# Causal attention with two heads over the 128 rows and scores in pairs: a two-layer transformer block on one core

## The chip, the cores and the metric

One core of one Trainium2 chip runs the whole program in one launch. The metric is device time in microseconds (us) of one execution, median over runs. Engines: TensorE (PE; PEld are its weight loads), VectorE (DVE), ScalarE (ACT), GpSimd (POOL), and SyncE (SP), whose queue issues most DMAs.

## The reference

Two layers over 2,048 tokens of 256 features: attention and a gated MLP with packed 4-bit weights, then attention and a mixture of experts. The change concerns the first layer's attention, which has 16 heads of 16 features, four batches of 512 tokens and a causal mask:

```python
Q = split_heads(Xn @ Wq + bq); K = split_heads(Xn @ Wk + bk); V = split_heads(Xn @ Wv + bv)
scores = jnp.einsum('bhqd,bhkd->bhqk', Q, K) / jnp.sqrt(jnp.float32(D_HEAD))
causal = jnp.tril(jnp.ones((n_ctx, n_ctx), dtype=bool))
scores = jnp.where(causal, scores, jnp.float32(-jnp.inf))
A = jax.nn.softmax(scores, axis=-1)
AV = jnp.einsum('bhqk,bhkd->bhqd', A, V)
```

## The kernel before

The stages follow each other, each in a block of its own, and a block begins when all engines have left the one before: constants (`make_constants`, L51), projection to Q, K and V (`project_qkv`, L152), attention (`attention`, L367), output projection and MLP, then the same for layer 1 and the experts.

`project_qkv` works on four chunks of 512 tokens. ScalarE rounds Q and K to a high part `hi` (L297), VectorE makes the rest `lo` (L262), and SyncE stores `hi` and `lo` of Q and of K to DRAM (L212) and the values (L215). ScalarE starts a chunk's `hi` only when all stores of the chunk before have landed (L293).

`attention` works on 16 units of four heads and 512 tokens (one batch). For each unit SyncE loads four blocks of 16 rows for Q and four for K (L461, `PARTS_16` L739), so that the parts of a head lie in rows 0 to 63 of a stack: products hi-hi, hi-lo, lo-hi and lo-lo come out of one matmul. The rows from 64 up hold zeros, except two rows from 96 on: the negated row maxima (and the rest of their rounding) in the Q stack, ones in the K stack.

- First pass (`scores_q`, L543): for each query block i of 128 (in the order 2, 1, 0, 3) and each head, a matmul over 96 rows gives scores of width (i+1)*128 (L564), and a bf16 matmul of the identity with `mask_q` adds the causal mask to the last 128 columns (L568). Heads share a PSUM bank where they fit, and there are two banks (`ps_1`). VectorE reduces a bank to row maxima (L701); the matmuls of a bank wait for the reduction before the last one (L558).
- The maxima are negated and split in two (`split_maxima`, L704), transposed by TensorE (L622), copied by ScalarE (L678), and written by two DMAs into the Q stack (L476).
- Second pass (`scores_k`, L572): for each key block j and head a matmul over all 128 rows gives transposed scores less the maxima (L586); ScalarE takes the exponential (L661), GpSimd clears the diagonal block's other half (L535).
- `values` (L590): four heads side by side, 32 columns of the array each, sum exponential times values (L600). The result is copied (L669), transposed (L613) and divided by the row sums (L723, L725).

Each engine's order is written out by hand. On TensorE `body(u)` (L629) mixes the first pass of unit u and u+1 with the second pass of u-1 and the values of u-2 and u-1; an engine never leaves this order, so whatever stands behind a waiting instruction waits with it. On SyncE `body(u)` (L487) issues the loads of unit u+2, then the maxima of u, then the store of unit u-2's output.

Of the kernel before, what the change touches and what calls it, by code (L numbers as in the profile page):

```python
# [13 lines left out]
ALU = mybir.AluOpType  # L14
# [36 lines left out]
def make_constants(nc, x_dram, x_sb, ident, ident_bf, mask_q):  # L51

    with ExitStack() as ctx:
# [11 lines left out]
        @block.gpsimd  # L65
        def _(pool):
            for t in (ident, ident_bf, mask_q):
                pool.memset(t[:, :], 0.0).then_inc(filled, 1)
            pool.wait_ge(filled, 3)
# [4 lines left out]
            pool.affine_select(out=mask_q[:, :], in_=mask_q[:, :], compare_op=ALU.is_ge, fill=NEG, base=0,  # L74
                               pattern=[[-1, P]], channel_multiplier=1).then_inc(shaped, 1)
            pool.wait_ge(shaped, 3)
# [75 lines left out]
def project_qkv(nc, tag, x_sb, ident, w, affine, q_dram, k_dram, v_dram, heads, pitch):  # L152
# [6 lines left out]
    with ExitStack() as ctx:  # L159
# [34 lines left out]
        NQ = 2 * KD  # L194

        @block.sync
        def _(sp):
# [10 lines left out]
            def body(c, more):  # L208
                for j, dst in enumerate((q_dram, k_dram)):
                    sp.wait_ge(lo_done, c * NQ + (j + 1) * KD)  # L210
                    for part, t in enumerate((hi, lo)):
# [7 lines left out]
            sp.wait_ge(qk_stored, 16 * 4 * NCH)  # L219
# [11 lines left out]
        def _(dve):  # L231
# [23 lines left out]
            def body(c, more):  # L255
                if more:
                    norm(c + 1)
                wait(dve, qk_stored, c * 64)
# [20 lines left out]
        def _(act):  # L279
# [10 lines left out]
            def body(c, more):  # L290
                if more:
                    roots(c + 1)
                wait(act, qk_stored, c * 64)  # L293
# [445 lines left out]
PARTS_16 = [(((0, 0), (16, 1), (32, 0), (48, 1)), ((0, 0), (16, 0), (32, 1), (48, 1)))]  # L739
# [1069 lines left out]
def program(nc, a, y):  # L1809

    with ExitStack() as ctx:
# [4 lines left out]
        mask_q = s.sbuf("mask_q", [P, P], BF16)  # L1816
        q_dram = nc.dram_tensor("q_parts", [2, D, T], F32, kind="Internal").ap()
        k_dram = nc.dram_tensor("k_parts", [2, D, T], F32, kind="Internal").ap()
# [3 lines left out]
        make_constants(nc, a["L0_attn_X"], x_sb, ident, ident_bf, mask_q)  # L1822

        for layer, heads, pitch, causal, parts in ((0, 16, 32, True, PARTS_16), (1, 4, 66, False, PARTS_64)):
# [4 lines left out]
            project_qkv(nc, f"qkv{layer}", x_sb, ident, w, affine, q_dram, k_dram, v_dram, heads, pitch)  # L1829
            attention(nc, f"att{layer}", ident, ident_bf, mask_q, q_dram, k_dram, v_dram, att_dram,  # L1830
                      heads, pitch, causal, parts, scale)
# [17 lines left out]

# [34 lines left out]
```

## Time and profile before

| what | us |
|---|---|
| median of 3 runs | 1626.88 (1625.31 to 1629.92) |
| the profiled execution | 1623.53 |
| its span from first to last instruction | 1621.8 |
| TensorE busy, and its weight loads | 1293.8 (80%), 907.9 (56%) |
| VectorE, ScalarE, GpSimd busy | 785.6 (48%), 378.7 (23%), 385.0 (24%) |

A busy TensorE is not one at its peak: the ends of matmuls are modelled, and weight loads between them are counted apart. PEclk is the granted share of TensorE's full clock, 2.4 GHz; the other level is 0.50, 1.2 GHz. The stage in question runs from 99 to 309 us of the span.

### The profile page before, as it was taken

The page shows a single profiled execution, that of the slowest core. Times are in us where ns is not written, and L with a number is a line of the kernel's source. Part 1 is how long each engine was busy: PE and PEld are TensorE (multiplying, and loading weights), DVE is VectorE, ACT ScalarE, POOL GpSimd, SP SyncE. Part 2 cuts the span into 40 slices and gives each one's busy share as a digit, 9 for nine tenths or more (in the row PEclk, how much of TensorE's full clock was granted, in tenths as well). Part 3 has the DMA queues.
Part 4 walks back from the last instruction along what each step waited for, and adds up shares of the span by engine and source line. Part 5 has one row for each costly group of instructions (what it writes and reads, how often), then busy time and mean ns, then how long its engine had stood idle before and what let it go on. Part 6 is the DMA issues. An engine that isn't in the chain of part 4 may idle for free. (4 is left out here: it accounts for less than half of the span.)

```text
span 1621.8 us, 23544 instructions
## 1 busy us (share of the span) xinstructions
PE 1293.8 (80%) x6028; PEld 907.9 (56%) x6028; DVE 785.6 (48%) x2451; ACT 378.7 (23%) x746; POOL 385.0 (24%) x478
## 2 busy tenths in 40 slices
PE   4859999758799999896998546910899999999960
PEld 2435555446688888653554444510667777777740
DVE  6746665277512222163443554400455665556546
ACT  1205454424211112021333121100122222222210
POOL 0042222342200000001000203775233333333320
PEclk9959998879999999998999757965899999999985
DMA  3598886321890000046442201222899999999959
GB/s 114 217 177 114 119 124 93 87 67 57 267 302 1 0 0 0 23 160 195 130 130 66 67 22 43 103 110 96 268 289 298 319 315 298 309 306 321 302 179 325
DMA packets 189717, 260.04 MB, mean 160 GB/s; under 512 B 43887, under 2 KB 119375, under 8 KB 189655
## 3 DMA queue, kind: packets, MB, share of 16 engines
q1 hardware_dynamic: 141847, 190.33, 42.9%
q10 hardware_dynamic: 35568, 34.74, 7.3%
q0 software_dynamic: 12240, 34.23, 5.9%
q8 instruction: 29, 0.48, 0.1%
q14 instruction: 33, 0.27, 0.1%
HBM read 173.11 MB, written 85.78 MB: 160 GB/s over the span
## 5 line engine op out<-in xcount | busy, mean ns | idle before, releaser
L1553 PE MATMUL experts_ps_gu<-experts_wgu,experts_xt 128*128 128x352 f32 x636 | 218.4, 466 | 5.0 <-DMA experts_wgu<-L_ffn_w_gate_up 3.8
L1689 POOL DMA_INDIRECT y_parts<-experts_y,experts_at x159 | 152.8, 961 | 285.3 <-DVE experts_y L1645 282.3
L701 DVE TENSOR_REDUCE att_mx<-att_ps 128x1 f32<-128x512 f32 (+3 forms) x240 | 152.0, 654 | 137.8 <-PE att_ps L568 71.1
L564 PE MATMUL att_ps<-att_ks,att_qs 96*128 96x512 f32 (+4 forms) x384 | 158.5, 479 | 29.9 <-DMA att_ks<-k_parts 27.5
L1574 PE MATMUL experts_ps_y<-experts_wd,experts_ht 96*128 96x256 f32 x636 | 163.9, 380 | 0.0
L1596 ACT ACTIVATE experts_xt<-experts_ps_x 128x256 f32<-128x256 f32 x159 | 61.1, 384 | 413.1 <-PE experts_ps_x L1542 413.1
L661 ACT ACTIVATE att_pt<-att_ps 128x1024 f32<-128x1024 f32 (+3 forms) x160 | 121.9, 766 | 137.3 <-PE att_ps L586 137.1
L1553 PEld LDWEIGHTS experts_ps_gu<-experts_wgu,experts_xt 128*128 128x128 f32 x636 | 121.1, 192 | 50.0 <-DMA experts_wgu<-L_ffn_w_gate_up 4.2
L564 PEld LDWEIGHTS att_ps<-att_ks,att_qs 96*128 96x128 f32 (+1 forms) x384 | 79.5, 210 | 94.2 <-issue 62.5
L1542 PE MATMUL experts_ps_x<-all_ident,experts_x 128*128 128x128 f32 x318 | 64.6, 285 | 72.0 <-DMA experts_x<-x_sorted 72.0
L1383 POOL DMA_INDIRECT x_sorted<-all_rows,moe_slots x96 | 96.8, 1008 | 93.2 <-DVE moe_slots L1376 64.2
L586 PE MATMUL att_ps<-att_qs,att_ks 128*128 128x512 f32 (+3 forms) x384 | 110.2, 384 | 9.3 <-DMA att_qs<-att_neg_t 8.2
L1574 PEld LDWEIGHTS experts_ps_y<-experts_wd,experts_ht 96*128 96x128 f32 x636 | 109.9, 193 | 8.8
L600 PE MATMUL att_ps_o<-att_pt,att_vs 128*32 128x512 f32 (+4 forms) x640 | 113.5, 481 | 0.5 <-POOL att_pt L535 0.5
L1031 PE MATMUL mlp_ps_y<-mlp_w_down,mlp_inner 128*128 128x256 f32 x512 | 112.4, 382 | 0.8 <-DVE mlp_inner L949 0.8
L1031 PEld LDWEIGHTS mlp_ps_y<-mlp_w_down,mlp_inner 128*128 128x128 f32 x512 | 97.8, 192 | 14.9 <-DVE mlp_inner L949 1.3
L949 DVE TENSOR_TENSOR mlp_inner<-mlp_gs,mlp_ps_u 128x512 f32<-128x512 f32 x64 | 43.8, 687 | 98.6 <-PE mlp_ps_u L1021 93.9
L1542 PEld LDWEIGHTS experts_ps_x<-all_ident,experts_x 128*128 128x128 f32 x318 | 50.5, 201 | 73.0 <-DVE experts_hid L1674 72.3
L1655 DVE SCALAR_TENSOR_TENSOR experts_placed<-experts_x,experts_owner,experts_part 128x6 f32<-128x6 f32 x159 | 35.4, 222 | 107.3 <-DMA y_parts<-experts_y,experts_at 105.8
L535 POOL TENSOR_SCALAR_AFFINE_SELECT att_pt<-att_pt 128x256 f32<-128x256 f32 x128 | 52.1, 408 | 147.5 <-ACT att_pt L661 147.2
L1563 PEld LDWEIGHTS experts_ps_h<-all_ident,experts_hid 128*96 128x96 f32 x318 | 49.1, 172 | 64.9 <-DVE experts_hid L1630 41.4
L1638 DVE COPY experts_ht<-experts_ps_h 96x256 f32<-96x256 f32 x159 | 66.9, 421 | 35.5 <-issue 20.6
(202 smaller groups left out, 2050.8 us busy)
## 6 DMA issues: line engine op xcount, KB each, us to landing
experts_wgu<-L_ffn_w_gate_up SPq DMA_DIRECT2D x159, 352.0 KB, 5.2
experts_wd<-L_ffn_w_down SPq DMA_DIRECT2D x159, 176.0 KB
experts_x<-x_sorted ACTq DMA_DIRECT2D x159, 136.0 KB, 5.1
x_sorted<-mlp_w_empty SPq DMA_DIRECT2D x26, 816.0 KB, 10.6
att_qs<-q_parts SPq DMA_DIRECT2D x112, 128.0 KB, 3.4
att_ks<-k_parts SPq DMA_DIRECT2D x112, 128.0 KB, 5.2
combine_got<-y_parts ACTq DMA_DIRECT2D x24, 512.0 KB, 9.5
q_parts<-qkv_hi SPq DMA_DIRECT2D x8, 512.0 KB, 2.9
```

The costliest lines, as they stand in the source:

```text
L564: ins = pe.matmul(out, qs[a][z][0:rows_a, h, i * P:(i + 1) * P], ks[a][z][0:rows_a, h, 0:width(i)], start=a == 0, stop=a == last_part and ...
L586: ins = pe.matmul(out, ks[a][z][:, h, jj * P:(jj + 1) * P], qs[a][z][:, h, off(jj):S], start=a == 0, stop=a == last_part)
L600: ins = pe.matmul(ps_o[h * pitch:(h + 1) * pitch, off(j):S], vs[z][:, j, h * pitch:(h + 1) * pitch], pt[:, j * hu + h, 0:S - off(j)], star ...
L661: act.activation(pt[:, 2 * n:2 * n + 2, 0:w], ps_2[:, n % 2, :, 0:w], ACT.Exp, scale=scale).then_inc(exp_done, 1)
L701: dve.tensor_reduce(mx[:, hs[0]:hs[-1] + 1, i], ps_1[:, (u.c * ng + g) % 2, 0:len(hs) * width(i)] .rearrange("p (h w) -> p h w", h=len(hs) ...
L1031: ins = pe.matmul(ps_y[:, i % 2, 0:D], inner[0:r, m, i * P:(i + 1) * P], w_down(m), start=m == 0, stop=m == nm - 1)
L1383: pool.indirect_dma_start(out=self.dram[:, :], out_offset=bass.IndirectOffsetOnAxis(ap=self.slots[:, k, i:i + 1], axis=0), in_=self.rows[: ...
L1542: ins = pe.transpose(ps_x[:, k * P:(k + 1) * P], x[u.slot][:, k:D:KD], ident[:, :])
L1553: ins = pe.matmul(ps_gu[:, u.bank, 0:2 * FE], xt[:, u.bank, k, :], wgu[u.slot][:, k, :], start=k == 0, stop=k == KD - 1)
L1574: ins = pe.matmul(ps_y[:, u.bank, 0:D], ht[u.c % 2][:, k, :], wd[u.slot][:, k, :], start=k == 0, stop=k == 1)
L1638: dve.tensor_copy(ht[u.c % 2][:, :, :], ps_h[0:FPAD, 0:2 * P].rearrange("p (k t) -> p k t", k=2))\
L1689: pool.indirect_dma_start(out=parts_dram[:, :], out_offset=bass.IndirectOffsetOnAxis(ap=at[u.slot][:, 0:1], axis=0), in_=y[u.slot][:, :], ...
```

## The change

The first layer gets an attention of its own, `causal_attention`; layer 1 keeps `attention`, with DRAM tensors of its own.

- A unit still has four heads. Two of them lie in one stack over the 128 rows: head m in rows m*64 to m*64+47 (three blocks of 16: Q parts hi, hi, lo and K parts hi, lo, hi), with the maxima in the two rows behind them and ones there in K. The index r says which of two such pairs lies in which half of the stack's free dimension. The host permutes the columns of Wq and Wk so that the stored order fits, and the projection stores three parts of Q and three of K.
- The matmuls of both passes come in pairs, m = 0 and 1, over rows 0 to 47 and 64 to 111 (0 to 49 and 64 to 113 in the second pass), each into its own PSUM bank. `ps_1` has three banks, and the transposes of maxima and output use one of them instead of the tensor `ps_tr`.
- Masks: for the blocks 3 and 2 (`NARROW`) a 128-column mask matmul for either bank behind the pair; for the blocks 1 and 0 (`WIDE`) a mask over the whole width of the bank, 512 or 256 columns, ahead of two pairs.
- The maxima go to the stack by four DMAs instead of two, and VectorE splits them by two operations for either m. K stacks are set to 1.0 by GpSimd whole, and a unit's first load waits for that. VectorE's loop is written out, without a loop instruction.

```diff
+Q_PARTS, K_PARTS = (0, 0, 1), (0, 1, 0)
+WIDE = (1, 0)
+NARROW = (3, 2)
...
+        ps_1 = s.psum("ps_1", [P, 3, S])
+        ps_2 = s.psum("ps_2", [P, 2, 2, S])
...
+            def load(u):
+                z = u.slot
+                b, g = u.turn, u.c % SLOTS
+                if not u.plus(-SLOTS).exists():
+                    sp.wait_ge(ones_set[z], 1)
+                for dram, stack in ((q_dram, qs), (k_dram, ks)):
+                    for m in range(2):
+                        head = g * hu % of_block + m
+                        src = dram[g * hu // of_block].rearrange("a (d x) t -> (a d) x t", x=of_block)
+                        sp.dma_start(stack[z][m * half:m * half + of_parts, :, :].bitcast(F32),
+                                     src[:, head:head + 3:2, bass.ds(b * S, S)]).then_inc(qk_loaded[z], 16)
...
+                ready()
+                w = width(i)
+                each = (r,) if i >= 2 else (0, 1)
+                outs = [ps_1[:, bank_of(place + m), 0:len(each) * w] for m in range(2)]
+                if i in WIDE:
+                    for m in range(2):
+                        pe.matmul(outs[m], ident_bf[:, :], masks(i), start=True, stop=False)
+                for a, r in enumerate(each):
+                    for m in range(2):
+                        at = slice(m * half, m * half + of_parts)
+                        ins = pe.matmul(outs[m][:, a * w:(a + 1) * w], qs[z][at, r, i * P:(i + 1) * P],
+                                        ks[z][at, r, 0:w], start=i not in WIDE,
+                                        stop=i not in NARROW and (i not in WIDE or a == len(each) - 1))
+                if i in NARROW:
+                    for m in range(2):
+                        ins = pe.matmul(outs[m][:, i * P:(i + 1) * P], ident_bf[:, :], mask_q[:, 0, 0:P],
+                                        start=False, stop=True)
+                ins.then_inc(s1_done, 1)
...
+                for m in range(2):
+                    at = slice(m * half, m * half + depth)
+                    ins = pe.matmul(ps_2[:, n % 2, m, 0:S - off(j)], ks[z][at, r, j * P:(j + 1) * P],
+                                    qs[z][at, r, off(j):S], start=True, stop=True)
+                ins.then_inc(s2_done, 1)
...
+                scores_q(u, 3, 0, 0, maxima(8))
+                scores_k(v, 0, 0)
+                values(t, 2)
+                scores_q(u, 3, 1, 2, maxima_and_output(9))
+                scores_k(v, 0, 1)
+                scores_q(w, 2, 0, 4, maxima(11))
+                scores_k(v, 1, 0)
+                values(t, 3)
+                scores_q(w, 2, 1, 6, maxima(13))
+                scores_k(v, 1, 1)
+                turn_maxima(u, maxima(14))
+                scores_q(w, 1, 0, 10, maxima_and_copy(16))
+                scores_k(v, 2, 0)
+                values(v, 0)
+                scores_k(v, 2, 1)
+                scores_q(w, 0, 0, 12, maxima(17))
+                scores_k(v, 3, 0)
+                turn_output(t, before_output)
+                values(v, 1)
+                scores_k(v, 3, 1)
```

In `scores_q(u, i, r, place, ready)` i is the query block, `place` sets the two banks (place and place + 1, modulo 3), and `maxima(n)` waits until n of the reductions, twelve per unit, are done, counted from the start of unit u's.

TensorE's order from the first pass of block 3 to the turning of the maxima, first before (`att_ks`, `att_qs`: the stacks; L564 first pass, L568 mask, L586 second pass, L600 values, L622 turning):

```order
L564 MATMUL att_ps<-att_ks_2,att_qs_2 128x384
L568 MATMUL att_ps<-all_mask_q,all_ident_bf 128x128
L564 MATMUL att_ps<-att_ks_2,att_qs_2 128x384
L568 MATMUL att_ps<-all_mask_q,all_ident_bf 128x128
...
L586 MATMUL att_ps<-att_qs_0,att_ks_0 128x384 x2
...
L600 MATMUL att_ps_o<-att_pt,att_vs 32x128 x4
```

and the same place in the change (L943 first pass, L948 narrow and L939 wide mask, L969 second pass, L983 values, L1002 turning):

```order
L943 MATMUL att_ps<-att_ks,att_qs 128x384 x2
L948 MATMUL att_ps<-all_mask_q,all_ident_bf 128x128 x2
L969 MATMUL att_ps<-att_qs,att_ks 128x384 x2
L983 MATMUL att_ps_o<-att_pt,att_vs 32x128 x4
L943 MATMUL att_ps<-att_ks,att_qs 128x384 x2
L948 MATMUL att_ps<-all_mask_q,all_ident_bf 128x128 x2
L969 MATMUL att_ps<-att_qs,att_ks 128x384 x2
L1002 MATMUL att_ps<-all_ident,att_neg 32x128
L939 MATMUL att_ps<-all_mask_q,all_ident_bf 128x512 x2
L943 MATMUL att_ps<-att_ks,att_qs 128x256 x4
L969 MATMUL att_ps<-att_qs,att_ks 128x256 x2
L983 MATMUL att_ps_o<-att_pt,att_vs 32x512 x4
```

The two heads of a bank pair now stand together with both masks behind them, and block 1's masks, 512 columns wide, stand ahead of its four matmuls and ahead of the 512-column values.

SyncE's queue at the projection's first chunk and at the first loads of the attention, before:

```order
L212 DMA q_parts<-qkv_hi 128x2x512
L212 DMA q_parts<-qkv_lo 128x2x512
L212 DMA k_parts<-qkv_hi 128x2x512
L212 DMA k_parts<-qkv_lo 128x2x512
L215 DMA v<-qkv_vs 128x4x512
...
L461 DMA att_qs_0<-q_parts 16x4x512 x4
L461 DMA att_ks_0<-k_parts 16x4x512 x4
...
L476 DMA att_qs_0<-att_neg_t 1x16x128 x2
```

and in the change:

```order
L221 DMA q_parts<-qkv_hi 128x2x512 x2
L221 DMA q_parts<-qkv_lo 128x2x512
L221 DMA k_parts<-qkv_hi 128x2x512
L221 DMA k_parts<-qkv_lo 128x2x512
L221 DMA k_parts<-qkv_hi 128x2x512
L227 DMA v<-qkv_vs 128x4x512
...
L852 DMA att_qs<-q_parts 48x2x512 x2
L852 DMA att_ks<-k_parts 48x2x512 x2
...
L869 DMA att_qs<-att_neg_t 1x8x128 x4
```

Six stores stand where four stood, four loads of 48 rows where eight of 16 stood, and four issues for the maxima where two stood.

## Rows read from the trace of the kernel before

**Rows 1.** Busy us by stretch: length, engines (instructions), granted clock, DMA share, GB/s.
```profile
99.00:309.00 210.00, 201.33 (x1360) 116.06 (x1360) 124.17 (x240) 101.08 (x161) 59.99 (x133) 0.92 0.73 105
```

**Rows 2.** TensorE's timeline, one unit: start, us, engine, line, operands, count [idle before].
```profile
203.39 0.64 PE L600 MATMUL att_ps_o<-att_pt,att_vs 128*32 128x256 f32 x8
...
204.29 0.23 PE L568 MATMUL att_ps<-all_mask_q,all_ident_bf 128*128 128x128 bf16 x1
...
204.66 0.23 PE L568 MATMUL att_ps<-all_mask_q,all_ident_bf 128*128 128x128 bf16 x1
204.70 0.71 PE L586 MATMUL att_ps<-att_qs,att_ks 128*128 128x512 f32 x2
205.31 0.44 PE L564 MATMUL att_ps<-att_ks,att_qs 96*128 96x384 f32 x1
...
209.36 1.06 PE L600 MATMUL att_ps_o<-att_pt,att_vs 128*32 128x512 f32 x8
...
212.12 0.62 PE L613 MATMUL att_ps_tr<-all_ident,att_osb 128*128 128x128 f32 x4
...
213.45 0.44 PE L586 MATMUL att_ps<-att_qs,att_ks 128*128 128x128 f32 x2
...
215.06 0.64 PE L600 MATMUL att_ps_o<-att_pt,att_vs 128*32 128x256 f32 x8
```

**Rows 3.** Timeline of TensorE: the second pass of units 0 and 14 begins.
```profile
118.75 1.22 PE L586 MATMUL att_ps<-att_qs,att_ks 128*128 128x512 f32 x2 [0.70 <-DMA att_qs<-att_neg_t]
...
289.84 0.71 PE L586 MATMUL att_ps<-att_qs,att_ks 128*128 128x512 f32 x2
```

**Rows 4.** Timeline of TensorE around the fall of its clock (unit 12).
```profile
262.65 0.73 PE L586 MATMUL att_ps<-att_qs,att_ks 128*128 128x512 f32 x2 [1.38 <-DMA att_qs<-att_neg_t]
263.31 0.92 PE L600 MATMUL att_ps_o<-att_pt,att_vs 128*32 128x256 f32 x8
...
272.60 1.62 PE L600 MATMUL att_ps_o<-att_pt,att_vs 128*32 128x512 f32 x8
```

**Rows 5.** Busy time by stretch: at the stage's start, and behind unit 12's wait.
```profile
104.00:112.00 8.00, 7.24 (x25) 4.60 (x24) 5.64 (x11) 0.00 (x0) 2.98 (x2) 0.50 1.12 150
...
263.60:273.70 10.10, 10.10 (x49) 5.41 (x41) 4.54 (x9) 4.72 (x7) 1.73 (x5) 0.50 0.71 108
```

**Rows 6.** Timeline of VectorE in the unit of rows 2.
```profile
204.56 1.29 DVE L701 TENSOR_REDUCE att_mx<-att_ps 128x1 f32<-128x512 f32 x2 [1.90 <-PE att_ps L568]
...
206.55 2.19 DVE L701 TENSOR_REDUCE att_mx<-att_ps 128x1 f32<-128x384 f32 x4 [0.18 <-PE att_ps L568]
```

**Rows 7.** Timeline of ScalarE in the same unit.
```profile
208.59 0.81 ACT L661 ACTIVATE att_pt<-att_ps 128x768 f32<-128x768 f32 x1 [0.35 <-PE att_ps L586]
209.55 0.27 ACT L678 ACTIVATE att_neg_t<-att_ps_tr 32x128 f32<-32x128 f32 x1 [0.15 <-PE att_ps_tr L622]
```

**Rows 8.** Timeline of SyncE's queue: the DMAs of the negated maxima.
```profile
209.84 1.16 SPq L476 DMA_DIRECT2D att_qs<-att_neg_t  x2
```

**Rows 9.** Busy time by stretch: the first chunk's stores, the first unit's loads.
```profile
37.00:45.00 8.00, 6.80 (x27) 4.16 (x26) 6.13 (x23) 1.23 (x2) 0.00 (x0) 1.00 1.03 379
91.00:97.00 6.00, 0.00 (x0) 0.00 (x0) 2.00 (x2) 0.00 (x0) 5.88 (x4) 0.50 1.09 133
```

**Rows 10.** Timelines around the projection's end: ScalarE, SyncE's queue.
```profile
76.10 1.27 ACT L297 ACTIVATE qkv_hi<-qkv_ps_qk,qkv_bqk 128x512 fp32r<-128x512 f32 x2 [6.46 <-DMA k_parts<-qkv_lo]
...
84.06 0.37 SPq L215 DMA_DIRECT2D v<-qkv_vs  x1
...
88.97 1.75 SPq L461 DMA_DIRECT2D att_qs<-q_parts  x4
```

**Rows 11.** Timeline of GpSimd in the first stage and at the attention's start.
```profile
2.02 0.29 POOL L74 TENSOR_SCALAR_AFFINE_SELECT all_mask_q<-all_mask_q 128x128 bf16<-128x128 bf16 x1
9.87 1.81 POOL L225 MEMSET qkv_vs<- 128x2048 f32 x1 [7.56 <-POOLq L53]
...
92.47 1.80 POOL L509 MEMSET att_ks<- 64x2048 f32 x1
```

More of the change, by code:

```diff
@@ L66, in _ @@
         def _(pool):
-            for t in (ident, ident_bf, mask_q):
+            for t in (ident, ident_bf):
                 pool.memset(t[:, :], 0.0).then_inc(filled, 1)
-            pool.wait_ge(filled, 3)
+            pool.memset(mask_q[:, :, :], 0.0).then_inc(filled, 1)
+            pool.memset(mask_wide[:, :], 0.0).then_inc(filled, 1)
+            pool.wait_ge(filled, 4)
             for t in (ident, ident_bf):
@@ L72, in _ @@
                                    pattern=[[-1, P]], channel_multiplier=1).then_inc(shaped, 1)
-            pool.affine_select(out=mask_q[:, :], in_=mask_q[:, :], compare_op=ALU.is_ge, fill=NEG, base=0,
+            for n, width in enumerate((P, 2 * P, 4 * P)):
+                for a in range(0, S, width):
+                    diagonal = mask_q[:, n, a + width - P:a + width]
+                    pool.affine_select(out=diagonal, in_=diagonal, compare_op=ALU.is_ge, fill=NEG, base=0,
+                                       pattern=[[-1, P]], channel_multiplier=1).then_inc(shaped, 1)
+            diagonal = mask_wide[:, S - P:S]
+            pool.affine_select(out=diagonal, in_=diagonal, compare_op=ALU.is_ge, fill=NEG, base=0,
                                pattern=[[-1, P]], channel_multiplier=1).then_inc(shaped, 1)
-            pool.wait_ge(shaped, 3)
+            pool.wait_ge(shaped, 2 + 4 + 2 + 1 + 1)
 def wait(eng, sem, n):
@@ L194, in project_qkv @@
         NQ = 2 * KD
+        n_stores = sum(len(parts) for parts in stacked) if stacked else 4
         @block.sync
@@ L257, in body @@
                     norm(c + 1)
-                wait(dve, qk_stored, c * 64)
+                wait(dve, qk_stored, c * 16 * n_stores)
                 for n in range(NQ):
@@ L1828, in program @@
             scale = (D // heads) ** -0.5 if layer == 0 else SCALE_1
-            project_qkv(nc, f"qkv{layer}", x_sb, ident, w, affine, q_dram, k_dram, v_dram, heads, pitch)
-            attention(nc, f"att{layer}", ident, ident_bf, mask_q, q_dram, k_dram, v_dram, att_dram,
-                      heads, pitch, causal, parts, scale)
+            project_qkv(nc, f"qkv{layer}", x_sb, ident, w, affine, q_dram, k_dram, v_dram, heads, pitch,
+                        stacked)
+            if layer == 0:
+                causal_attention(nc, "att0", ident, ident_bf, mask_q, mask_wide, q_dram, k_dram, v_dram, att_dram,
+                                 heads, pitch, scale)
+            else:
+                attention(nc, "att1", ident, ident_bf, None, q_dram, k_dram, v_dram, att_dram, heads, pitch, False,
+                          PARTS_64, scale)
             if layer == 1:
```

312 lines of the change are left out of this document (301 added, 11 removed).

## The prediction

> **What bounds the kernel now.** I read the table of busy time by stretch first. From 99 to 309 us the kernel does nothing but the first layer's attention, and in these 210 us TensorE is busy for 201.3, VectorE for 124.2, ScalarE for 101.1 [rows 1]; the change lies in this stage and in the projection ahead of it. Next I read TensorE's own timeline of one unit at a granted clock of 1.00 [rows 2]. The same 256-column value product starts at 203.39 and again at 215.06: one undisturbed unit takes 11.67 us. Two 512-column score matmuls of the second pass start 0.61 apart from what follows (204.70 to 205.31), so one takes 0.305 us, of which 0.213 are 512 columns at 2.4 GHz and 0.09 the weights. By that sum 384, 256 and 128 columns take 0.25, 0.20 and 0.145. A mask adds some 0.05: it starts at 204.66 and the next matmul at 204.70. A unit has 16 matmuls per pass, four of each width: 4 x 0.90 = 3.6 us for either pass and 16 x 0.05 = 0.8 for the masks. What is left of 11.67, that is 3.7 us, are the value products and transposes.
>
> The run has more than the undisturbed unit: from the second pass of unit 0 at 118.75 to that of unit 14 at 289.84 there are 14 units, so 12.22 us on average [rows 3]. The difference is waits for the negated maxima's DMA, and one fall of the clock: unit 12's second pass waited 1.38 us [rows 4], and from 263.6 to 273.7 the granted clock was 0.50, the 1.2 GHz level, though TensorE was busy for all of those 10.1 us [rows 5].
>
> **What side by side is worth.** The old value products run on four bands of 32 columns; eight instructions of 512 columns end 1.06 us after the first starts from 209.36 on [rows 2], where eight in a row would need 8 x 0.305 = 2.4. So small matmuls in different parts of the array do overlap on this chip. The new score matmuls use two bands of rows, 0 to 63 and 64 to 127, with 48 and 50 rows in each. No row shows that split. Its bounds are a full overlap (a pair costs one matmul) and none; I take full overlap, since the column bands are the nearest row. Then either pass costs 1.8 us instead of 3.6. The masks become 8 narrow ones (0.4) and 4 wide ones: two of 512 columns and two of 256, 0.21 and 0.11 each without a slow weight load, 0.64. TensorE's work falls from 11.67 to 3.6 + 1.04 + 3.7 = 8.3 us per unit.
>
> **Why the unit does not become 8.3.** The first pass now fills two PSUM banks at a time out of three, and a pair may start only when VectorE has reduced what held its banks. VectorE has 12 reductions: eight as before, two of 2x256, and two of 256 columns for the one of 4x128. The 512-column ones take 0.69 and follow each other 0.60 apart (two in 1.29), the 384-column ones 0.55 [rows 6]. A reduction starts 0.27 after the mask's start that ends its bank (mask of 204.29 [rows 2], reduction of 204.56). With t = 0 at block 3's first pair:
> - Pair 0.31, masks 0.1, 0.27 until VectorE starts, 0.69 for the first bank: the second pair of block 3 starts at 1.4.
> - Its first bank is reduced by 2.75; block 2's first pair starts at 2.8. TensorE's own queue (second-pass pair, 256-column values, pair) ends at 2.1: 0.7 idle.
> - VectorE finishes block 3 at 3.35, and then splits the maxima. That took 0.70 (from 205.85 to 206.55, [rows 6]) and now has two more small operations, 0.85. Block 2's first reduction ends at 4.75, its second pair starts at 4.8. TensorE has 1.0 idle.
> - Block 1 needs all four banks of block 2, at 6.4. It also waits for the copy of the turned maxima, which shares its bank and stands behind a 0.81 exponential on ScalarE (that ran 208.59 to 209.40, the copy 0.27 from 209.55, [rows 7]): 6.7. TensorE has 1.1 idle.
> - Block 1 takes two wide masks and two pairs, 0.85; behind it, in TensorE's order, stand a second-pass pair, the 512-column values (1.0) and another pair: block 0 starts at 9.0, with its maxima ready earlier.
> - Block 0, a pair, the output's transposes with the 384-column values (1.33, from 212.12 to 213.45, [rows 2]) and a pair: the next unit at **11.15 us**.
>
> So the full clock gives 11.15 per unit against 12.22: 14 x 1.07 = 15 us less. The transfer of the negated maxima is four issues now, at 1.16/2 = 0.58 each [rows 8], so 2.3 us instead of 1.16; it starts at 6.7 and must land by 11.5, and the loads ahead of it are 768 KB instead of 1,024 KB per unit, which at the 133 GB/s of these loads [rows 9] is 2 us less queue. I cost it at nothing; if that cover were gone, all units would grow by what is missing, some 1 us.
>
> **The clock.** A unit now holds about 2.8 us of idle TensorE, most of it in one stretch between 2.1 and 6.7, where it works for some 1.8 of 4.6 us. One wait of 1.38 us in a unit that otherwise had none was followed by 10.1 us at 1.2 GHz [rows 4, 5]. And at the start of the stage, where only first-pass scores run, the clock was 0.50 though TensorE was busy for 7.24 of 8 us [rows 5]. What the lower level costs: from the start of the 256-column values to that of the 512-column values took 209.36 - 203.39 = 5.97 at full clock and 272.60 - 263.31 = 9.29 at the lower level [rows 2, 4], a factor of 1.56. TensorE's 8.3 us become 12.9; of the idle 2.8 some 2.2 stay, since VectorE keeps its speed: 15.1 per unit. I expect the clock to fall in the idle stretch of nearly every unit, and to rise in the dense half behind it: half the time at either level, (11.15 + 15.1) / 2 = **13.1 us** per unit. The Trainium skill has this case (TensorE: Matmul & The Clock Gate, A second HAM failure mode: psum-queue depth-cycling): a kernel that cycles through PSUM banks idles briefly so often that its clock swings between both levels. The trace agrees as far as it goes, with one fall of 10.1 us; by the undisturbed unit alone the sum would be rival 1's 1615, by this rule the forecast's.
>
> **Around the stage.** The projection stores six parts per chunk instead of four. Four of 512 KB and 1 MB of values move at 379 GB/s [rows 9], so two more take 2.8 us. They hide in the first two chunks; before the last one ScalarE waited 6.46 us for these stores [rows 10], so 2.8 us come on top there; and behind the last chunk (its last store is issued at 84.06, the attention's first load at 88.97 [rows 10]) between 0 and 2.8; I take 2.1, since little but stores is left there: +4.9. Then the attention's first load now waits for a GpSimd memset of half the 1.80 us one [rows 11], +1.0, and moves 768 KB: 1.9 to 3.8 us less. Sum +2. The first units' scores go from hand-off to hand-off at the low clock as before, +1. The eight added masks on GpSimd in the first stage (0.29 each) hide behind its 7.56 us of idle time [rows 11]. Layer 1 is not touched.
>
> **Sum.** 14 x (13.1 - 12.22) = +12.3, +3 around it: +15, against the profiled execution's own 1623.53, which is 3.35 below the median of the runs shown. On the median: 1626.9 + 15 = **1642 us**. A measurement of this kernel can tell 0.3%, 4.9 us.
>
> **Rivals.**
> 1. *The clock holds at 2.4 GHz.* Then 14 x 1.07 = -15, +3: 1615, faster. It decides at whether the idle stretch of a unit is too short to bring the clock down. For it: a pause of the size of each single one (0.7, 1.0, 1.1) is below the 1.38 of [rows 4]. Against: three lie within 4.6 us. If each of the six hand-offs is 0.1 quicker the units reach 10.55: 1607.
> 2. *It stays at 1.2 GHz throughout*, as in the stage's first 20 us. 14 x 2.9 = +40, the last two units +2, +3: 1672.
> 3. *The pairs don't overlap.* Then both passes keep 7.2 us, TensorE 11.9 with the masks, and the hand-offs add some 0.6: 12.5 per unit, +4, +3: 1634.
> 4. *Changing between row bands and the whole array costs time.* The passage from 512-column scores to values shows none: 0.305 per score matmul with or without it. Taking up to 0.1 for 12 changes on the chain, 12.3 per unit and a steady clock: 1631. The Trainium skill says (TensorEngine Tiling, Key Properties) that changing the tiling mode drains TensorE; no run here shows the cost for row bands.
>
> **How the numbers follow.** Forecast 0.40, with its own range 1630 to 1655 (a quarter to three quarters of the time at the low level); rival 1 0.34, rival 2 0.12, rival 3 0.08, rival 4 0.06. Faster by over 0.3%: rival 1 and a little of 4, 0.36. Within: 0.09, from the forecast's lower edge and rivals 3 and 4. Slower: 0.55. The range of 1606 to 1670 takes in rival 1 nearly whole, the forecast, rivals 3 and 4, and the lower half of rival 2.
>
> **What would show it.** Right: first-pass matmuls in pairs that start together; second pass 0.31 per 512-column pair; TensorE idle on VectorE's reductions ahead of blocks 2 and 1; a granted clock that changes several times between 125 and 300 us. Wrong: a clock of 1.00 there with a unit near 11 us (rival 1), pairs in a row of 0.6 (rival 3), or gaps at the masks that no semaphore explains (rival 4). The stage's first matmul should start some 2 us later.

## The result, and the profile after

The change makes the kernel slower: 1666.21 us (median of 10 runs, 1659.81 to 1676.93) against 1630.18 (10 runs, 1611.63 to 1637.03) on the same chip, a ratio of 1.0241 with a 95% interval of 1.0204 to 1.0279. The profiled execution took 1652.61 us, 13.6 less than its median; its span is 1650.9 us, 29.1 more than before's; the medians differ by 36.0.

Below, "the stage" runs from the first first-pass matmul to the end of the attention's last transposes (in e7 and e8 below it begins with the mask ahead of that matmul). It took 209.2 us before (99.28 to 307.84 + 0.66) and takes 239.0 now (100.86 to 339.19 + 0.66), 29.8 more. The rest of the program drifts: from one profile of this study to another TensorE's part of the experts, from its first matmul to its last, took 428.0 to 448.8 us with nothing changed in it. So the runs are compared by the stage and by one unit of it, and the ratios of the times stand beside these.

Before, first and last matmul of the stage, in TensorE's timeline (start, us, engine, line, operands, count [idle before]):

```profile
99.28 0.66 PE L564 MATMUL att_ps<-att_ks,att_qs 96*128 96x384 f32 x1 [15.98 <-DMA att_ks<-k_parts]
...
307.84 0.66 PE L613 MATMUL att_ps_tr<-all_ident,att_osb 128*128 128x128 f32 x4 [0.72 <-ACT att_osb L669]
```

After, the first busy line of the page:

```profile
PE 1290.9 (78%) x5964; PEld 871.0 (53%) x5964; DVE 782.6 (47%) x2497; ACT 378.2 (23%) x746; POOL 374.1 (23%) x480
```

TensorE's busy time is what it was (1293.8 before), although the first layer's score matmuls now run two beside each other. The stretches of the stage say why. After, busy time by stretch (length, PE, PEld, DVE, ACT, POOL with their instructions, granted clock, DMA share, GB/s):

```profile
125.00:152.00 27.00, 24.88 (x114) 9.04 (x114) 12.10 (x28) 10.05 (x16) 5.15 (x13) 0.50 0.23 49
206.40:216.60 10.20, 8.23 (x70) 3.87 (x67) 6.66 (x16) 5.67 (x9) 2.67 (x7) 1.00 0.50 116
216.80:220.00 3.20, 3.20 (x16) 0.91 (x14) 1.29 (x2) 0.60 (x1) 0.41 (x1) 0.50 0.02 5
200.00:300.00 100.00, 84.41 (x580) 34.88 (x582) 57.53 (x130) 45.91 (x74) 23.66 (x58) 0.87 0.39 89
```

Before, it rose at 124 us and stood at 1.00 until unit 12's wait [rows 4]; the same view of before:

```profile
120.00:263.00 143.00, 139.13 (x1000) 80.54 (x999) 92.28 (x178) 74.91 (x119) 39.17 (x96) 0.99 0.83 120
```

Now it is 0.50, the 1.2 GHz level, until 152 us, and then it changes twice in every unit: some 10.2 us at 1.00 and 3.4 us at 0.50, from 192.8 to 315.6 us without an exception. Where in a unit it falls, TensorE's timeline shows. After, one unit from block 3's first pair to the next (columns as above):

```profile
209.14 0.45 PE L943 MATMUL att_ps<-att_ks,att_qs 48*128 48x512 f32 x2
209.53 0.28 PE L948 MATMUL att_ps<-all_mask_q,all_ident_bf 128*128 128x128 bf16 x2
209.74 0.50 PE L969 MATMUL att_ps<-att_qs,att_ks 50*128 50x512 f32 x2
210.18 0.64 PE L983 MATMUL att_ps_o<-att_pt,att_vs 128*32 128x256 f32 x8
210.74 0.50 PE L943 MATMUL att_ps<-att_ks,att_qs 48*128 48x512 f32 x2
211.18 0.28 PE L948 MATMUL att_ps<-all_mask_q,all_ident_bf 128*128 128x128 bf16 x2
211.39 0.51 PE L969 MATMUL att_ps<-att_qs,att_ks 50*128 50x512 f32 x2
212.25 0.44 PE L943 MATMUL att_ps<-att_ks,att_qs 48*128 48x384 f32 x2 [0.35 <-DVE att_mx L1110]
...
214.33 0.44 PE L943 MATMUL att_ps<-att_ks,att_qs 48*128 48x384 f32 x2 [0.70 <-DVE att_mx L1110]
...
216.50 0.90 PE L939 MATMUL att_ps<-all_mask_q,all_ident_bf 128*128 128x512 bf16 x2 [0.93 <-ACT att_neg_t L1082]
...
218.27 1.93 PE L983 MATMUL att_ps_o<-att_pt,att_vs 128*32 128x512 f32 x8
...
220.45 0.39 PE L939 MATMUL att_ps<-all_mask_q,all_ident_bf 128*128 128x256 bf16 x2
...
222.78 0.45 PE L943 MATMUL att_ps<-att_ks,att_qs 48*128 48x512 f32 x2
```

A unit is 222.78 - 209.14 = 13.64 us. It has three waits, ahead of block 2's two pairs and of block 1's masks, 0.35 + 0.70 + 0.93 = 1.98 us in all. Behind the third one the clock is at 0.50, and what then runs is the unit's longest piece of streaming: the 512-column values take 1.93 us, where they took 1.06 [rows 2]. Behind 3.4 us at 0.50, in which TensorE did not wait, the clock is up again.

The units at the start are longer still. After, where the second passes of units 0, 1, 2 and 14 begin (answering to [rows 3]):

```profile
122.82 0.79 PE L969 MATMUL att_ps<-att_qs,att_ks 50*128 50x512 f32 x2
...
138.60 0.79 PE L969 MATMUL att_ps<-att_qs,att_ks 50*128 50x512 f32 x2
...
154.56 0.49 PE L969 MATMUL att_ps<-att_qs,att_ks 50*128 50x512 f32 x2
...
319.02 0.50 PE L969 MATMUL att_ps<-att_qs,att_ks 50*128 50x512 f32 x2
```

Units 0 and 1 took 15.78 and 15.96 us, at 1.2 GHz but for the last 2.8 us of unit 1. All 14 took 196.20 us, 14.01 on average, against 171.09 and 12.22 before: 25.1 of the 29.1 us.

### The profile page after: what moved, and what is told of

The parts are those of the page before. It is cut to its first block and busy times, and to the rows that moved or that the text cites. A ratio compares the mean times of both kernels' runs of the same rounds, so it can differ in the third digit from the quotient of the medians.

```text
span 1650.9 us, 23343 instructions
## 1 busy us (share of the span) xinstructions
PE 1290.9 (78%) x5964; PEld 871.0 (53%) x5964; DVE 782.6 (47%) x2497; ACT 378.2 (23%) x746; POOL 374.1 (23%) x480
## 5 line engine op out<-in xcount | busy, mean ns | idle before, releaser
L1110 DVE TENSOR_REDUCE att_mx<-att_ps 128x1 f32<-128x384 f32 (+2 forms) x192 | 106.7, 597 | 111.1 <-PE att_ps L943 62.0
L1065 ACT ACTIVATE att_pt<-att_ps 128x1024 f32<-128x1024 f32 (+3 forms) x128 | 89.6, 705 | 120.8 <-PE att_ps L969 120.8
L1452 PEld LDWEIGHTS mlp_ps_y<-mlp_w_down,mlp_inner 128*128 128x128 f32 x512 | 98.0, 192 | 15.1 <-DVE mlp_inner L1370 1.3
L943 PE MATMUL att_ps<-att_ks,att_qs 48*128 48x384 f32 (+3 forms) x256 | 53.8, 463 | 36.7 <-DMA att_ks<-k_parts 18.7
L1409 ACT ACTIVATE mlp_gs<-mlp_ps_g 128x512 f32<-128x512 f32 x64 | 37.5, 595 | 182.1 <-PE mlp_ps_g L1442 182.1
L2066 DVE TENSOR_SCALAR experts_y<-experts_ps_y,experts_share 128x256 f32<-128x256 f32 x159 | 75.6, 475 | 1.1 <-PE experts_ps_y L1995 1.0
L713 DVE TENSOR_REDUCE att_mx<-att_ps 128x1 f32<-128x512 f32 x64 | 44.0, 691 | 64.6 <-PE att_ps L576 64.4
## 6 DMA issues: line engine op xcount, KB each, us to landing
experts_wd<-L_ffn_w_down SPq DMA_DIRECT2D x159, 176.0 KB
```

The costliest lines, as they stand in the source:

```text
L943: ins = pe.matmul(outs[m][:, a * w:(a + 1) * w], qs[z][at, r, i * P:(i + 1) * P], ks[z][at, r, 0:w], start=i not in WIDE, stop=i not in NA ...
L1065: act.activation(pt[:, 2 * n:2 * n + 2, 0:w], ps_2[:, n % 2, :, 0:w], ACT.Exp, scale=scale).then_inc(exp_done, 1)
L1110: ins = dve.tensor_reduce(out, bank.rearrange("p (h w) -> p h w", w=w), AX_X, ALU.max)
L1452: ins = pe.matmul(ps_y[:, i % 2, 0:D], inner[0:r, m, i * P:(i + 1) * P], w_down(m), start=m == 0, stop=m == nm - 1)
L2066: dve.tensor_scalar(y[u.slot][:, :], ps_y[:, u.bank, 0:D], share[u.slot][:, 0:1], None, ALU.mult)\
```

## The experiments

All runs start from the changed kernel. What was measured, unit by unit, is in one table: a unit's mean from the turning of unit 3's maxima to that of unit 13's, the granted clock and TensorE's busy share over these ten units, the stage, the median (of 10 executions for the change, e5, e6 and e9, 8 for e1, 4 for the others) and its ratio, with the 95% interval, to the kernel before as it was measured beside that run.

| run | unit | clock | busy | stage | median | ratio to before |
|---|---|---|---|---|---|---|
| before | 12.39 | 0.96 | 97% | 209.2 | 1624.35 to 1630.18 | 1 |
| the change | 13.72 | 0.86 | 86% | 239.0 | 1666.21 | 1.0241 (1.0204 to 1.0279) |
| e1 fillers | 12.10 | 1.00 | 97% | 215.2 | 1641.84 | 1.0092 (1.0059 to 1.0126) |
| e2 values early | 12.58 | 0.91 | 87% | 221.0 | 1647.26 | 1.0128 (1.0080 to 1.0177) |
| e3 split later | 15.36 | 0.67 | 92% | 260.7 | 1683.19 | 1.0378 (1.0318 to 1.0438) |
| e4 no masks | 13.71 | 0.61 | 84% | 228.8 | 1651.41 | 1.0155 (1.0105 to 1.0204) |
| e5 early + fillers | 11.54 | 1.00 | 95% | 207.8 | 1628.79 | 1.0032 (0.9993 to 1.0072) |
| e6 no masks, early + fillers | 10.07 | 1.00 | 87% | 177.8 | 1613.49 | 0.9906 (0.9868 to 0.9944) |
| e7 wide masks | 14.67 | 0.85 | 83% | 258.1 | 1687.42 | 1.0356 (1.0266 to 1.0446) |
| e8 wide masks, early | 14.20 | 0.83 | 86% | 244.2 | 1666.64 | 1.0242 (1.0167 to 1.0316) |
| e9 early, later + fillers | 11.17 | 1.00 | 96% | 204.2 | 1623.89 | 0.9975 (0.9940 to 1.0011) |
| e10 no masks, early, later + fillers | 9.64 | 0.98 | 89% | 176.0 | 1604.73 | 0.9836 (0.9778 to 0.9893) |
| e11 no masks, early | 13.33 | 0.64 | 85% | 223.6 | 1649.98 | 1.0143 (1.0092 to 1.0194) |
| e12 = e10, warmed up | 9.51 | 1.00 | 89% | 172.3 | 1597.11 | 0.9816 (0.9759 to 0.9874) |

**e1: work that nobody needs, in the waits.**

```diff
+            def fill_idle(u, n, bank, count):
+                if not u.exists():
+                    return
+                wait(pe, max_done, maxima_before(u, n))
+                for _ in range(count):
+                    pe.matmul(ps_1[:, bank, :], ident_bf[:, :], mask_q[:, 2, :], start=True, stop=True)
...
+                fill_idle(u, 10, 1, 1)
                 scores_q(w, 2, 0, 4, maxima(11))
...
+                fill_idle(u, 12, 0, 2)
                 scores_q(w, 2, 1, 6, maxima(13))
...
+                fill_idle(u, 15, 0, 3)
                 scores_q(w, 1, 0, 10, maxima_and_copy(16))
```

> Six mask matmuls of 512 columns, whose result nobody reads, stand in TensorE's three waits of a unit (one ahead of block 2's first pair, two ahead of its second, three ahead of block 1), each in a bank that is free by then. Theory A (the idle stretch brings the clock down, and the lower level costs some 1.5 of a unit's 13.64 us): the granted clock stays at 1.00 once it is there, a unit takes 12.1 to 12.4 us though TensorE has more to do, and the execution ends 18 to 30 us earlier, at 1620 to 1633. Theory B (hand-offs between TensorE and VectorE alone set the unit, the clock is a bystander): a unit stays at 13.6 to 14.0 and the time at 1650 to 1658.

The clock stays at 1.00 and the unit is 12.08 us (216.49 - 204.41). e1, busy time by stretch, and TensorE's timeline from one unit's last fillers (L1012) to the next one's:

```profile
140.00:300.00 160.00, 156.00 (x1152) 64.47 (x1150) 105.01 (x240) 84.00 (x134) 43.67 (x107) 1.00 0.42 90
```

```profile
204.41 0.82 PE L1012 MATMUL att_ps<-all_mask_q,all_ident_bf 128*128 128x512 bf16 x3
205.27 0.59 PE L939 MATMUL att_ps<-all_mask_q,all_ident_bf 128*128 128x512 bf16 x2
...
209.99 0.45 PE L943 MATMUL att_ps<-att_ks,att_qs 48*128 48x512 f32 x2
...
216.49 0.82 PE L1012 MATMUL att_ps<-all_mask_q,all_ident_bf 128*128 128x512 bf16 x3
```

Theory A holds for the clock and the unit: six matmuls more per unit, and it is 1.56 us shorter. All of it lies behind the third wait, where the change's clock falls to 0.50. From block 1's masks to the next unit's first pair e1 takes 209.99 - 205.27 = 4.72 us and the change 222.78 - 216.50 = 6.28; the rest of the unit, in which the three waits stand, takes 7.36 in both. So the fillers neither lengthened nor shortened a hand-off. The stage falls by 23.8 us; the median, at 1641.84, stays 9 above the expected range; in e1's profile the experts' part took 439.9 us, against 428.0 in the change's. What the hand-offs and the pairs cost at full clock is 12.08, hardly less than before's 12.22 with its one fall of the clock.

**e2: real work in the longest wait.**

```diff
+                values(v, 0)
                 scores_q(w, 1, 0, 10, maxima_and_copy(16))
                 scores_k(v, 2, 0)
-                values(v, 0)
```

> The 512-column values are moved ahead of block 1's masks, into the wait of 0.93 us that ends on the copy of the maxima. Theory A (clock): real work of 1.06 us fills the longest wait; 0.35 and 0.70 are left, the clock holds at 1.00, a unit takes about 11.3 us (12.1 less most of 0.93), and the time is 1605 to 1620, faster than before. If the clock still falls once a unit, 12.7 us and about 1632. Theory B (the chain of reductions from bank to bank sets the unit, whatever TensorE does between): 13.4 to 13.9, 1645 to 1655.

The undisturbed unit is 11.70 us, but the clock still falls, in about two units of three, which then take 12.8 to 13.1. A wait of 0.55 is new: block 0's masks now come before block 1's maxima are reduced (in e2 at 208.94 us). The mean unit, 12.58, is near theory A's second case and far from theory B's 13.4 to 13.9. The time is no help: 1647.26 is 15 above the 1632 of A's second case and inside B's range.

**e3: one hand-off shortened.**

```diff
-                split_maxima(u)
                 maxima(w, 2, 0, 4)
+                split_maxima(u)
```

(with two buffers of `mx` by turns)

> VectorE reduces block 2's first pair before it splits the maxima (with two buffers of maxima by turns), so block 2's second pair no longer waits for the split. Theory A: the wait of 0.70 ahead of that pair goes to about 0; whether the clock still falls then is open, since 0.35 and 0.93 or a little more are left: 11.4 to 11.6 per unit and about 1615 if it holds, 12.9 and 1636 if it falls as now. Theory C (the wait only moves): the maxima are turned 0.5 to 0.7 later, block 1 waits for their copy by as much more, and the unit keeps its 13.6 us: 1648 to 1655.

By its stage, 260.7 us, it is the slowest of all; its clock was 0.67 on average. e3, TensorE's timeline in a unit at 1.00, and busy time by stretch right behind it:

```profile
220.23 0.44 PE L943 MATMUL att_ps<-att_ks,att_qs 48*128 48x384 f32 x2 [0.35 <-DVE att_mx L1110]
...
221.55 0.44 PE L943 MATMUL att_ps<-att_ks,att_qs 48*128 48x384 f32 x2
...
222.96 0.28 PE L1002 MATMUL att_ps<-all_ident,att_neg 128*32 128x128 f32 x1 [0.37 <-DVE att_neg L1130]
223.99 0.61 PE L939 MATMUL att_ps<-all_mask_q,all_ident_bf 128*128 128x512 bf16 x2 [0.76 <-DVE att_mx L1110]
```

```profile
224.50:240.00 15.50, 15.44 (x79) 6.41 (x78) 7.01 (x17) 5.31 (x8) 2.86 (x7) 0.50 0.28 61
```

The wait ahead of block 2's second pair is gone, as theory A said; 0.37 of it went to the turning, and block 1's wait is 0.76 instead of 0.93. With 0.35 ahead of block 2 the unit waits 1.48 us instead of 1.98, and still the clock does worse: units of 13.3 and 17.4 us alternate. Neither forecast has the time. The last row is the one to remember: TensorE was busy for 15.44 of 15.50 us, waited for nobody, and the clock stayed at 0.50. So it is not waits alone that keep it down: here it stayed down while TensorE did not wait. A busy share in a profile is no full account of TensorE's work, though, since the ends of matmuls are modelled.

**e4: no masks in the first pass.**

```diff
-WIDE = (1, 0)
-NARROW = (3, 2)
+WIDE = ()
+NARROW = ()
```

(with `start` and `stop` True for each score matmul, and VectorE's plain reduction kept)

> All mask matmuls of the first pass are left out, so that a row's maximum is taken over its unmasked scores too (the diagonal is still cleared behind the exponentials). Theory D (each change between row bands and the whole array costs about 0.1 us, since a pair's weights aren't loaded before the array is empty): a first-pass pair and the second-pass pair behind it follow each other at 0.33 instead of the 0.60 that a pair with masks takes now, and at full clock a unit falls from 12.1 to 10.5 to 11; TensorE has less to do, so the clock falls as now or more: 11.5 to 12.5 in all, 1617 to 1633. Without a cost of changes: pair and next pair at 0.43, the masks' own 0.22 per pair gone and no more.

Theory D holds. e4, TensorE's timeline at full clock, a first-pass pair and the second-pass pair behind it:

```profile
256.94 0.50 PE L943 MATMUL att_ps<-att_ks,att_qs 48*128 48x512 f32 x2
257.28 0.40 PE L969 MATMUL att_ps<-att_qs,att_ks 50*128 50x512 f32 x2
```

They follow at 0.34; in the change the second-pass pair starts 0.65 behind (211.39 - 210.74), of which 0.21 are the masks. But the clock was at 0.61 on average, so the mean unit was 13.71, level with the change's 13.72 and above the 11.5 to 12.5 that I gave: less work, and no time saved per unit. The stage is 10.2 us shorter all the same, since its first units are (10.49 and 11.53 where the change has 13.23 and 16.99, from one turning to the next). The time, 1651.41, is 18 above my range.

**e5 and e6: e2 with fillers, with and without masks.**

```diff
+                fill_idle(u, 10, 1, 1)
                 scores_q(w, 2, 0, 4, maxima(11))
...
+                fill_idle(u, 12, 0, 2)
                 scores_q(w, 2, 1, 6, maxima(13))
...
+                values(v, 0)
                 scores_q(w, 1, 0, 10, maxima_and_copy(16))
                 scores_k(v, 2, 0)
-                values(v, 0)
                 scores_k(v, 2, 1)
+                fill_idle(u, 15, 0, 2)
                 scores_q(w, 0, 0, 12, maxima(17))
```

> The values moved early as in the second run, and unread mask matmuls of 512 columns in the waits that this leaves: one ahead of block 2's first pair, two ahead of its second, two ahead of block 0. Theory A (the clock is lost to the lack of columns in the waits, and the second run only lacked these): the granted clock stays at 1.00 and every unit takes 11.7 to 11.9 us, as the second run's undisturbed units did (11.70); the stage then takes 209 to 212 us from its first to its last matmul, against 209.2 before and 215.2 with the first run's fillers, and the time is within 0.5% of before. Theory B: as the second run, 12.4 on average and 221 us.

> The same without the masks of the first pass (a row's maximum is taken over its unmasked scores too; the diagonal is still cleared behind the exponentials). The fillers stand beside the hand-offs, the masks stood on them. Theory A with D (changes between row bands and the whole array cost 0.1 each): the clock stays at 1.00, pairs follow pairs at 0.33, and a unit takes 10.4 to 10.9 us: the stage 190 to 198, the time 10 to 18 us below before. If the clock falls: 12 to 13 per unit and a stage of 215 to 225.

In both the clock holds at 1.00, as theory A said. e5's unit is 11.54, 0.16 below its range, its stage of 207.8 us is level with before, and so is its time. e6 is 10.07 per unit, 0.3 to 0.8 below what I expected, its stage 12 us below, and it is the first version that beats the kernel before, by 0.9%. It leaves out the masks, which the kernel before has: there they cost some 0.8 us of a unit by the prediction's reading, an estimate. No run takes them out of the kernel before, so how much of this gain, and of e10's, the pairs have is not shown.

**e7 and e8: wide masks for all blocks, without and with the values early.**

```diff
-WIDE = (1, 0)
-NARROW = (3, 2)
+WIDE = (3, 2, 1, 0)
+NARROW = ()
```

> The blocks 3 and 2 too get their masks over the bank's whole width, ahead of the pair, instead of 128 columns behind it. A unit streams 2,560 mask columns more (1.07 us at full clock), on the hand-offs, not in the waits; and a first-pass pair is followed by the second-pass pair at once. Theory A: more columns in the thin stretch keep the clock up in most units; by rows 0.22 more mask ahead of a 512 pair on each hand-off, less 0.1 for the change saved: 12.2 to 12.6 per unit, a stage of 216 to 224 against 239.0, and 1632 to 1640. Theory B (hand-offs alone): each of four hand-offs is 0.1 to 0.3 longer, 14.2 to 14.8 per unit, 1660 or more.

> Wide masks for all blocks and the values moved early. Theory A: no wait of 0.93 is left and the masks bring columns: the clock stays at 1.00, 11.7 to 12.2 per unit, a stage of 209 to 216, a time within 0.5% of before. If the clock falls as in the second run: 12.5 to 13 and a stage of 222 or more.

Both theories of e7 miss something. Units that ran at 1.00 took 12.8 us, since the masks stand on the hand-offs: more than A's 12.2 to 12.6. And more mask columns there did not hold the clock, 0.85; the mean of 14.67 lies in B's range, but not for B's reason. e8 likewise: 12.25 in its best unit, 13.75 to 13.85 in most. At 1.00 the wider masks on the hand-offs made the unit 0.7 us longer than e1's 12.08; e1's 3,072 unread columns, which stand in waits, lengthened no hand-off.

**e9 and e10: e5 and e6 with the maxima split later** (e3's edit; the two fillers ahead of block 2's second pair go, one stands ahead of the turning, `fill_idle(u, 14, 2, 1)`).

> With the masks: values moved early, maxima split later (as in the third run), and unread mask matmuls in what is left: one ahead of block 2's first pair, one ahead of the turning, two ahead of block 0. Theory A (the third run lost to the clock alone; the shorter hand-off itself is a gain): the clock stays at 1.00 and a unit takes 10.8 to 11.0 us (11.52 of the fifth run less the wait of some 0.6 ahead of block 2's second pair), the stage 197 to 202 us, the time 1615 to 1622. Theory C (the wait only moves, behind the turning): 11.4 to 11.6 and 206 to 209.

> The same without the masks of the first pass (a row's maximum is taken over its unmasked scores too). Theory A: 10.05 of the sixth run less 0.6, 9.3 to 9.6 per unit at 1.00, a stage of 166 to 172 us, and a time some 8 us below the sixth run's 1613. Theory C: 9.9 to 10.1, 176 to 179.

With the clock held, e3's shorter hand-off is a gain: 11.17 instead of 11.54 and 9.43 in e10's undisturbed units instead of 10.05. With masks it lies between the two theories, 0.4 of the 0.6 kept, and so does e9's stage. e9, the best version that keeps the masks, can't be told from before. e10 is 1.6% faster, though its clock fell at 229 us, which made one unit 11.0; its unit is near theory A's range, its stage of 176.0 us is 4 above it and at the edge of theory C's.

**e11: e6 without its fillers** (the diff of e6 less the three `fill_idle`).

> The sixth run without its fillers: no masks of the first pass, values early, nothing added. Theory A (the fillers' columns are what holds the clock): TensorE has less to do than in any other version, the clock falls to 0.50 in most units, 11.5 to 13.5 per unit, a stage of 200 to 222 us against 177.8. Rival: with the longest wait filled and the masks off the hand-offs the clock holds by itself: 9.9 to 10.1 per unit and 178.

e6 and e11, busy time by stretch, the same 75 us of either:

```profile
200.00:275.00 75.00, 64.62 (x537) 27.45 (x542) 52.00 (x118) 47.56 (x77) 24.74 (x61) 1.00 0.41 86
```

```profile
200.00:275.00 75.00, 62.89 (x384) 27.26 (x382) 45.09 (x102) 34.91 (x58) 17.91 (x44) 0.64 0.39 92
```

Five unread matmuls per unit are all that differs, and they are worth 3.26 us per unit and 45.8 us of the stage: 223.6 without, 177.8 with them. Theory A holds; the unit is within its range, the stage 1.6 us beyond it. That they act through the clock shows in the one unit that e11 ran almost wholly at 1.00: it took 10.33 us from turning to turning, near e6's 10.07, where its units at 0.62 took 13.65. e11, TensorE's timeline and busy time by stretch there:

```profile
272.48 0.27 PE L1002 MATMUL att_ps<-all_ident,att_neg 128*32 128x128 f32 x1
...
282.81 0.39 PE L1002 MATMUL att_ps<-all_ident,att_neg 128*32 128x128 f32 x1
```

```profile
272.50:281.50 9.00, 7.03 (x67) 3.17 (x65) 7.14 (x17) 5.87 (x10) 2.88 (x8) 1.00 0.48 109
```

**e12: e10 with a warm-up** (the fillers are doubled up to unit 0, these 14 too, so that 28 and two of block 2's stand ahead of the first scores).

```diff
+                if isinstance(u.n, int) and u.n == -1:
+                    fill_idle(u, 0, 1, 14)
```

> The tenth run with 14 unread mask matmuls of 512 columns ahead of the stage's first scores, while the first loads are under way, and double fillers up to unit 0. Theory A (the stage's start is at 1.2 GHz because TensorE stands idle while it waits for the loads, and the first units pay for it): the clock is at 1.00 by 105 us instead of 127, and the stage is 3 to 6 us shorter than the tenth run's. Rival (the first units wait for VectorE's reductions and the clock there costs nothing): within 1 us of it.

e12, TensorE's timeline at the stage's start, and busy time by stretch behind it:

```profile
95.27 8.61 PE L1013 MATMUL att_ps<-all_mask_q,all_ident_bf 128*128 128x512 bf16 x29 [11.65 <-PEq L167]
103.81 0.44 PE L943 MATMUL att_ps<-att_ks,att_qs 48*128 48x384 f32 x2
```

```profile
101.00:109.00 8.00, 6.14 (x32) 2.48 (x30) 3.98 (x8) 0.00 (x0) 0.00 (x0) 1.00 1.11 227
111.00:125.00 14.00, 10.52 (x37) 4.45 (x36) 10.23 (x25) 4.80 (x6) 1.22 (x3) 0.50 0.39 77
```

The clock rose by 101 us, but the scores began 3.0 us later than e10's (100.84), and from 111 to 127 us the clock was at 0.50 again. From the first scores the stage is 3.7 us shorter, within theory A's 3 to 6, but it ends at 276.1 against 276.9. So nothing is shown for a warm-up: the medians' intervals overlap, and e10 had a fall of the clock that e12 had not. That the units' start pays for the low clock stays open.

## Why the prediction was right, and where its sizes were off

The direction, the mechanism and the wide range of 1606 to 1670 held. The size did not: 1642 was 24 us short of the median, which lies above the forecast's own range of 1630 to 1655 and nearer to the second rival's 1672. The working gave +15; the profiles differ by 29.1 and the medians by 36.0. Two errors also partly hide each other: the hand-offs were costed 0.93 us per unit too short (step 2), the clock 0.39 too dear (step 3), so that 13.1 came nearer to 13.64 than either term deserved.

1. **Pairs overlap: right, but a pair costs more than one matmul.** Both matmuls of a pair lie in one row of 0.45 to 0.51 us. I took 0.31 for a 512-column pair, "a pair costs one matmul". Behind masks or values it takes 0.44 (209.74 to 210.18). The weights' rows show the difference. Before, at 1.00, the weight loads of a mask and of the second pass behind it:

```profile
204.65 0.10 PEld L568 LDWEIGHTS att_ps<-all_mask_q,all_ident_bf 128*128 128x128 bf16 x1 [0.16 <-issue]
204.66 0.31 PEld L586 LDWEIGHTS att_ps<-att_qs,att_ks 128*128 128x128 f32 x2
```

After, the same place:

```profile
211.17 0.11 PEld L948 LDWEIGHTS att_ps<-all_mask_q,all_ident_bf 128*128 128x128 bf16 x2 [0.24 <-issue]
211.39 0.19 PEld L969 LDWEIGHTS att_ps<-att_qs,att_ks 50*128 50x128 f32 x2
```

And in e6, at 1.00, a first-pass pair and the second-pass pair behind it:

```profile
201.35 0.19 PEld L943 LDWEIGHTS att_ps<-att_ks,att_qs 48*128 48x128 f32 x2 [0.41 <-DVE att_mx L1121]
201.46 0.19 PEld L969 LDWEIGHTS att_ps<-att_qs,att_ks 50*128 50x128 f32 x2
```

Before, the next weights came 0.01 behind the mask's. After masks over the whole array the pair's weights come 0.22 later (so in all 44 such places at 1.00 between 160 and 320 us), together with the start of the pair itself. Behind another pair they come after 0.11, while that pair still runs, and pairs follow at 0.34. This is the mechanism of my fourth rival, priced there at up to 0.1 per change and given a chance of 0.06: the 0.1 is right (0.44 against 0.34). It was no rival, it came together with the forecast. The third rival's pairs in a row of 0.6 did not come, and neither did my own sign of 0.31 per pair. The Trainium skill (TensorEngine Tiling, Key Properties) says that a change of the tiling mode drains TensorE; the trace agrees, with this 0.1 us.

2. **Hand-offs: right in place, 0.93 us too short in sum.** With t = 0 at block 3's first pair, the second pair came at 1.60 (I had 1.4), block 2's at 3.11 and 5.19 (2.8 and 4.8), block 1 at 7.36 (6.7), and at full clock in e1 the next unit at 12.08 (11.15). The second pair does not wait for VectorE at all (no idle time stands at 210.74): pair, masks, pair and values, each pair longer as in step 1, fill the 1.60. I had it wait for a reduction, so that 1.4 was near is luck. Each later step is 0.1 to 0.3 longer than I had it. TensorE's idle time was 1.98 instead of 2.8, in the three places named.

3. **The clock: right in kind, half as long as I had it.** It falls behind the last wait of every unit and rises in the dense half. It costs 13.64 - 12.08 = 1.56 us per unit, and e1 shows that all of this lies behind that wait; "half the time at either level" gave 13.1 - 11.15 = 1.95, and it was a quarter of the time, but with the 512-column values in it. The Trainium skill's section on cycling through PSUM banks (TensorE: Matmul & The Clock Gate, A second HAM failure mode: psum-queue depth-cycling) names short idle times between groups of matmuls as the cause of such swings; the change's units agree, and e3's 15.5 us without idle time at 0.50 do not, so the measurement decides that this isn't the whole of it.

4. **The start: the step that failed most for its size, and why is not shown.** I let the prologue grow by 1 us and gave every unit the same 13.1. From the first scores to the first second pass it took 21.96 us against 19.47 (+2.5), and units 0 and 1 stayed at 1.2 GHz until 152 us, where before the clock rose at 124; they took 4.5 us more than two steady units.

5. **Around the stage: right.** I had +2 for the first scores, and they came 1.58 later (100.86 against 99.28). After, timelines of ScalarE, SyncE's queue, GpSimd and TensorE there (answering to [rows 10, 11]):

```profile
78.34 2.42 ACT L309 ACTIVATE qkv_hi<-qkv_ps_qk,qkv_bqk 128x512 fp32r<-128x512 f32 x4 [8.42 <-DMA k_parts<-qkv_hi]
...
86.33 1.25 SPq L227 DMA_DIRECT2D v<-qkv_vs  x1
94.58 0.82 SPq L852 DMA_DIRECT2D att_qs<-q_parts  x2
...
93.60 3.63 POOL L901 MEMSET att_ks<- 128x1024 f32 x4 [81.11 <-POOLq L167]
...
100.86 0.69 PE L943 MATMUL att_ps<-att_ks,att_qs 48*128 48x384 f32 x2 [18.66 <-DMA att_ks<-k_parts]
```

ScalarE waited 8.42 instead of 6.46 (+2.0, forecast 2.8). From the last store's issue to the first load's it took 8.25 instead of 4.91 (+3.3, forecast 2.1 + 1.0), and from there to the first scores 6.28 instead of 10.31 (-4.0, forecast -1.9 to -3.8). The maxima's four issues took 2.73 us (forecast 2.3), from 216.38 to 219.11, well ahead of the next second pass at 223.38; costing them at nothing was right. After, SyncE's queue and TensorE there:

```profile
216.38 2.73 SPq L869 DMA_DIRECT2D att_qs<-att_neg_t  x4
...
223.38 0.50 PE L969 MATMUL att_ps<-att_qs,att_ks 50*128 50x512 f32 x2
```

6. **The sum.** 14 units: +25.1, where I had +12.3. The gap of 12.8 is 7.6 from the steady unit (14 x (13.64 - 13.1)), 4.5 from units 0 and 1, and 0.7 from unit 3, which took 14.3. Prologue +2.5, first scores +1.6, and from unit 14's second pass to the stage's end 20.83 instead of 18.66: +2.2, which I had at 0. Together 31.4; the rest of the program was 2.3 shorter.

The first rival's clock came with fillers, but not its gain: at 1.00 the unit is 12.1, not 11.15. The second is what units 0 and 1 did, 15.9 where it had 15.1.

## What to carry to other kernels

Where hand-offs come to pace TensorE, taking matmul time away can lengthen the kernel, as this change did: look at the granted clock of each stretch before and after, and price both levels. Fill waits first with real work from behind (e2's values), and what is left with unread matmuls into a free bank, which beat the same kernel without them by 3.26 us per unit (e6 against e11) but did not always hold the clock (e10 at 229 us). Keep matmuls over row bands next to each other, and not between ones over the whole array: here that was 0.34 against 0.44 us per 512-column pair.

## What the runs showed of the hardware that I had not expected

- A busy TensorE is not a fast one: in e3 it stood at 0.50 for 15.5 us with 15.44 of them busy and no wait, while e6, busy for 64.62 of 75 us, held 1.00, and e11 was at 1.00 for 9 us with 7.03 of them busy. What tells these apart is not settled here; e6 had unread 512-column masks in its waits, e3 and e11 none.
- In these traces the weights for a pair over row bands were not loaded while a mask over the whole array ran (0.22 us behind the mask's weights, 0.01 before the change); behind another pair they were (0.11).
- A warm clock did not last through the first units' hand-offs: e12 had 1.00 at 101 us and 0.50 again by 111.
